# Causal attention between two feed-forward blocks: the probabilities of a group are summed in the group's own round

## The diff under test

VectorE adds the probabilities of group g in round g; before, it added those of group g+1 there. Within the round the order was: take of place 2g, two units, take of place 2g+1, third unit. It becomes: two units, take of place 2g, third unit, take of place 2g+1; in groups that begin with a diagonal unit only the first unit stands ahead of the first take. GpSimd, too, adds its unit in the group's own round, ahead of the masks of group g+1; its six units are others (5, 11, 14, 23, 29, 32 instead of 8, 11, 14, 20, 23, 32), again six full ones. The job that makes V of chunk 1 for the next pair moves from place 23 to place 19, that is from the round of the denominators of chunk 1 to that of chunk 2, in both cases behind them. In the last pair the three units of the last group are added in the last round instead of the one before.

```diff
--- before.py
+++ after.py
@@ -61,7 +61,7 @@
     DIAGS, SUMS = len(diag_rank), sum(len(e[1]) for e in UNITS_OF)
 
 
-    POOL_SUMS = (8, 11, 14, 20, 23, 32)
+    POOL_SUMS = (5, 11, 14, 23, 29, 32)
 
 
 
@@ -74,8 +74,8 @@
 
     JOBS = [
         (10, "den", 3, 0), (11, "WT", 0, 1), (12, "K", 3, 1), (13, "out", 3, 0), (14, "Q", 3, 1), (15, "V", 3, 1),
-        (16, "K", 2, 1), (17, "V", 2, 1), (18, "den", 2, 0), (20, "K", 1, 1), (21, "out", 2, 0), (22, "den", 1, 0),
-        (23, "V", 1, 1), (24, "K", 0, 1), (25, "out", 1, 0), (26, "den", 0, 0), (27, "V", 0, 1), (28, "Q", 2, 1),
+        (16, "K", 2, 1), (17, "V", 2, 1), (18, "den", 2, 0), (19, "V", 1, 1), (20, "K", 1, 1), (21, "out", 2, 0),
+        (22, "den", 1, 0), (24, "K", 0, 1), (25, "out", 1, 0), (26, "den", 0, 0), (27, "V", 0, 1), (28, "Q", 2, 1),
         (29, "out", 0, 0), (30, "Q", 1, 1), (31, "WoT", 0, 1), (32, "Q", 0, 1),
     ]
     FIRST_JOBS = [(-1, "WT", 0, 0), (-1, "xa", 3, 0), (-1, "xa", 2, 0), (-1, "K", 3, 0), (-1, "Q", 3, 0),
@@ -788,19 +788,25 @@
             sum_squares(0)
             pool.wait_ge(y_turned, CHUNKS)
             pool.memset(yT[:, :], 0.0).then_inc(yT_cleared, 1)
-            def unit(pair, u):
+            def add_last(pair, g):
+                if G * g + 2 in POOL_SUMS:
+                    add_probs(pair, G * g + 2)
+
+            def mask_unit(pair, u):
                 if u in diag_rank:
                     mask(pair, u)
-                if u in POOL_SUMS:
-                    add_probs(pair, u)
 
             def round_of(pair, g, jobs):
-                if g + 1 < GROUPS or jobs is not LAST_JOBS:
-                    for u in range(G * (g + 1), G * (g + 2)):
-                        unit(pair + u // UNITS, u % UNITS)
+
+                add_last(pair + g // GROUPS, g % GROUPS)
+                units = range(G * (g + 1), G * (g + 2)) if g + 1 < GROUPS or jobs is not LAST_JOBS else ()
+                for u in units[:2]:
+                    mask_unit(pair + u // UNITS, u % UNITS)
+                for u in units[2:]:
+                    mask_unit(pair + u // UNITS, u % UNITS)
 
             for u in range(G):
-                unit(0, u)
+                mask_unit(0, u)
             for g in range(ROT):
                 round_of(0, g, FIRST_JOBS)
             with pool.Fori(0, PAIRS - 1) as p:
@@ -1017,9 +1023,12 @@
                             take(i, base, e, pair + 1 if e[3] else pair, chain + chain_before(jobs, i), first)
 
                 def add_unit(u):
-                    if u < UNITS or jobs is not LAST_JOBS:
-                        add_probs(pair + u // UNITS, u % UNITS)
-
+                    add_probs(pair + u // UNITS, u % UNITS)
+
+                diagonal = G * g % UNITS in diag_rank
+                add_unit(G * g)
+                if not diagonal:
+                    add_unit(G * g + 1)
                 if jobs is LAST_JOBS and g == GROUPS - 1:
                     norm_scale(6, late, True)
                     dve.scalar_tensor_tensor(shift_t[:, late], mv[:, late, 0], -1.0, scale_t[:, late], ALU.mult,
@@ -1027,10 +1036,10 @@
                 takes_at(2 * g)
                 if jobs is LAST_JOBS and g == GROUPS - 2:
                     ask_roots(late, True)
-                add_unit(G * (g + 1))
-                add_unit(G * (g + 1) + 1)
+                if diagonal:
+                    add_unit(G * g + 1)
+                add_unit(G * g + 2)
                 takes_at(2 * g + 1)
-                add_unit(G * (g + 1) + 2)
 
             def first_take(i):
                 take(i, 0, FIRST_JOBS[i], 0, chain_before(FIRST_JOBS, i), first=True)
@@ -1055,8 +1064,6 @@
             for i, e in enumerate(FIRST_JOBS):
                 if e[0] < 0 and i > XA2_JOB:
                     first_take(i)
-            for u in range(G):
-                add_probs(0, u)
             for g in range(ROT):
                 round_of(0, g, FIRST_JOBS, 0, 0, first=True)
             dve.wait_ge(yT_cleared, 1)
```

## The computation

```python
def _L0_attn_ref(x, Wq, Wk, Wv, Wo):
    SOFTCLAMP = 50.0
    SCALE = DH ** (-0.5)                       # H, DH = 16, 64
    q = jnp.einsum('bnd,fd->bnf', x, Wq).reshape(b, n, H, DH).transpose(0, 2, 1, 3)
    k = jnp.einsum('bnd,fd->bnf', x, Wk).reshape(b, n, H, DH).transpose(0, 2, 1, 3)
    v = jnp.einsum('bnd,fd->bnf', x, Wv).reshape(b, n, H, DH).transpose(0, 2, 1, 3)
    sim = jnp.einsum('bhid,bhjd->bhij', q, k) * SCALE
    sim = SOFTCLAMP * jnp.tanh(sim / SOFTCLAMP)
    causal = jnp.tril(jnp.ones((n, n), dtype=bool))
    sim = jnp.where(causal, sim, jnp.finfo(sim.dtype).min)
    attn = jax.nn.softmax(sim, axis=-1)
    out = jnp.einsum('bhij,bhjd->bhid', attn, v)
    out = out.transpose(0, 2, 1, 3).reshape(b, n, H * DH)
    return jnp.einsum('bnf,df->bnd', out, Wo)

x = L0_attn_x                                  # 1 x 2048 x 128
x = x + 0.5 * _L0_ffn_ref(_layernorm(x, axis=-1), L0_ffn_w_up, L0_ffn_w_down)
x = x + _L0_attn_ref(_layernorm(x, axis=-1), L0_attn_Wq, L0_attn_Wk, L0_attn_Wv, L0_attn_Wo)
x = x + 0.5 * _L0_ffn_ref(_layernorm(x, axis=-1), L0_ffn_w_up, L0_ffn_w_down)
```

## Where the time went without the edit

| what | value |
|---|---|
| median of 3 runs | 771.56 us (771.05 to 771.92) |
| profiled execution, its own time | 767.52 us |
| its span in the profile | 765.8 us |
| TensorE (PE) busy | 686.8 us, 90% |
| ScalarE (ACT) busy | 615.5 us, 80% |
| VectorE (DVE) busy | 567.0 us, 74% |
| GpSimd (POOL) busy | 250.5 us, 33% |

### One profiled run, no edit

How to read it: one execution, slowest core, us unless ns; L and a number is a source line. 1 busy time by engine, 2 the same in 40 slices (tenths; PEclk the granted TensorE clock), 3 DMA queues, 4 the chain that set the end, 5 groups by cost and what they waited for, 6 DMA issues and landing times.

```text
span 765.8 us, 13816 instructions
## 1 busy us (share of the span) xinstructions
PE 686.8 (90%) x4554; PEld 358.8 (47%) x4554; DVE 567.0 (74%) x847; ACT 615.5 (80%) x653; POOL 250.5 (33%) x175
## 2 busy tenths in 40 slices
PE   2968989999899989898989999998989898999776
PEld 2544545544445445444544444444544454454344
DVE  5356777886788678877788778877787788768863
ACT  3858897788787978789878978787878887899774
POOL 3321234414341432324342343142423324242231
PEclk9987999999999999999999999999999999999999
DMA  3000000000000000000000000000000000000001
GB/s 96 1 11 1 1 5 12 1 1 5 10 0 0 3 0 10 0 0 3 10 0 0 3 10 0 0 3 9 1 0 0 3 0 0 0 1 0 1 1 55
DMA packets 9524, 4.98 MB, mean 6 GB/s; under 512 B 672, under 2 KB 9376, under 8 KB 9504
## 3 DMA queue, kind: packets, MB, share of 16 engines
q1 hardware_dynamic: 8832, 4.20, 2.0%
q10 hardware_dynamic: 672, 0.52, 0.2%
HBM read 3.67 MB, written 1.05 MB: 6 GB/s over the span
## 4 chain that ended last, share of the span: by engine, by line
PE 31%; issue 19%; DVE 15%; POOL 10%; ACT 9%; DVEq 0%; ACTq 0%; POOLq 0%
PE psum L473 11%; PE psum L451 8%; POOL psums L786 7%; DVE psums L1009 6%; ACT clamped L654 5%; PE psum L404 4%; POOL probs L779 4%; ACT probs L668 3%; DVE psums L1007 3%; PE psum L410 2%; PE psum L434 2%; PE psum L342 1%; PE psum L429 1%; DVE rden L982 1%; DVE den_t L974 1%
## 5 line engine op out<-in xcount | busy, mean ns | idle before, releaser
L654 ACT ACTIVATE clamped<-psum 128x1024 f32<-128x1024 f32 (+1 forms) x288 | 269.1, 970 | 71.8 <-PE psum L451 71.3
L668 ACT ACTIVATE probs<-clamped 128x2048 f32<-128x2048 f32 (+2 forms) x200 | 272.3, 1366 | 26.1 <-ACT clamped L654 16.7
L1009 DVE TENSOR_TENSOR psums<-psums,probs 128x1024 f32<-128x1024 f32 (+3 forms) x240 | 252.1, 1050 | 17.0 <-POOL psums L786 4.7
L473 PE MATMUL psum<-probs,V 128*64 128x512 f32 (+3 forms) x1280 | 252.9, 533 | 0.0
L786 POOL TENSOR_TENSOR psums<-psums,probs 128x1024 f32<-128x1024 f32 x48 | 114.4, 2382 | 337.0 <-DVE psums L1009 337.0
L451 PE MATMUL psum<-Qs,K 64*128 64x512 f32 (+3 forms) x1920 | 220.4, 372 | 0.1
L451 PEld LDWEIGHTS psum<-Qs,K 64*128 64x128 f32 x1920 | 161.0, 185 | 70.7 <-issue 38.0
L473 PEld LDWEIGHTS psum<-probs,V 128*64 128x64 f32 x1280 | 90.4, 138 | 154.3 <-issue 151.7
L779 POOL TENSOR_TENSOR probs<-probs,causal 128x256 f32<-128x256 f32 (+1 forms) x96 | 105.5, 1120 | 106.6 <-ACT probs L668 105.8
L404 PE MATMUL psum<-xaT,WT 128*64 128x512 f32 x256 | 72.4, 647 | 25.9 <-DVE WT L961 14.4
L932 DVE CAST Qs<-psum 128x512 fp32r<-128x512 f32 x31 | 21.4, 692 | 56.5 <-PE psum L404 56.5
(11 more groups left out here) (101 smaller groups left out, 427.2 us busy)
## 6 DMA issues: line engine op xcount, KB each, us to landing
X<-in_L_attn_x_dram SPq DMA_DIRECT2D x4, 256.0 KB, 5.3
out_dram<-X SPq DMA_DIRECT2D x4, 256.0 KB, 2.4
raw_qkv<-in_L_attn_Wq_dram SPq DMA_DIRECT2D x8, 64.0 KB, 1.8
raw_qkv<-in_L_attn_Wk_dram SPq DMA_DIRECT2D x8, 64.0 KB, 1.9
raw_qkv<-in_L_attn_Wv_dram SPq DMA_DIRECT2D x8, 64.0 KB, 2.0
raw_o<-in_L_attn_Wo_dram SPq DMA_DIRECT2D x8, 64.0 KB, 1.9
w_up_nat<-in_L_ffn_w_up_dram ACTq DMA_DIRECT2D x1, 256.0 KB, 4.1
w_dn_nat<-in_L_ffn_w_down_dram ACTq DMA_DIRECT2D x1, 256.0 KB, 4.9
```

The source lines that it names most:

```text
L473: last = pe.matmul(o, V[:, jt, DH * a:DH * (a + 1)], probs[:, u % PBUF, a, col:col + width], start=first, stop=last_one)
L654: act.activation(clamped[:, u % CBUF, :, off:CH], S(u % G)[:, :, off:CH], ACT.Tanh, scale=SCALE / SOFTCLAMP).then_inc(clamp_done, 1)
L668: act.activation(probs[:, u % PBUF:u % PBUF + n, :, off:CH], clamped[:, u % CBUF:u % CBUF + n, :, off:CH], ACT.Exp, scale=SOFTCLAMP).then_ ...
L1009: dve.tensor_tensor(total, total, new, ALU.add).then_inc(summed, 1)
```

## Forecast, written ahead of the run

The prediction took TensorE to set the attention's pace, with 35.1 us of side-bank waits; 20.7 us (V, output) plus 7 us (WT) made 28 us, less 6 us, about 22 us off: 749 us, between 736 and 766.

## On the chip

Run time went down by 2.5%.

The changed kernel takes 751.27 us (median of four runs, 750.43 to 751.5) against 771.3 us (768.56 to 771.92) of the kernel before, run beside it: a ratio of 0.9745, with a 95% interval of 0.972 to 0.977.

A forecast was written before the change was run, and what follows sets the result against it.

The forecast's parts named there:

- The sum of 22 us: Whole kernel: 28 us off TensorE's path, less 6 us taken back, about 22 us gained.
- TensorE's waits for the side bank are the price: Attention: TensorE's visible waits are almost all for VectorE to empty the side bank, 35.1 us in all.
- the waits for V and for the output, 20.7 us, vanish: Attention: with sums moved ahead of the first take, waits of 10.4 and 10.3 us should nearly vanish.
- strongest counter-case: Denominator rounds: first takes behind two sums, TensorE waits about 1.5 us in several per pair, near 780 us; slower 0.11.
- the wait for WT halves: Round of the denominators: about 1 us of TensorE's 2.04 us wait for WT goes, 7 us over seven pairs.
- GpSimd's units change nothing: Attention sums: no work is removed, the same units are added and GpSimd keeps six full ones; no size given.
- What was taken back, 6 us: Single rounds turning to ScalarE's pace with three score slots, and the last pair's sums ending later: 6 us back.

## Afterwards

### Why the prediction was right, with terms that were not

**The main cause.** The gain of 20 us (ratio 0.9745, interval 0.972 to 0.977) comes from two moves that shorten TensorE's waits for VectorE to empty the one side bank, less one part of the change that costs. Summing a finished group, most of it ahead of the round's first take, alone took the kernel to 757.9 us (ratio 0.9845). Moving, besides, the job that makes V of chunk 1 out of the round of chunk 1's denominators brought that to 744.9 us (0.9660); without the moved sums the same move brought only 0.2% (767.5 us). GpSimd's new units then cost 6.4 us, 744.9 to 751.3.

The two moves do not need each other to shorten a pair: where the clock did not fall, they took 1.9 and 0.6 us off a pair of 81.3 us alone, and 2.8 us together. With only one of them, though, each pair keeps a wait of about 2 us, 2.04 us for the turned weights WT or 2.23 us for V, and TensorE's granted clock fell to 0.50 in five or three of the seven pairs of the profiled execution, at 1.7 us each. With both and the old units no wait in the loop was over 1.40 us, and the clock fell in none.

**Time and direction.** Forecast were 749 us, between 736 and 766; measured 751.3. The sum of 22 us came out as 20, from terms that partly cancel.

**That TensorE's waits for the side bank are the price** was right. They were 35.1 us of the trace before; of the three kinds only 5.0 us, for WT, are left.

**That the waits for V and for the output, 20.7 us, vanish** holds for the rows, not for the cause and not for the sum. The step that failed is that the new order does it all. With the moved sums alone the longest wait for V, in the round of the last K job, grew from 1.15 to 2.23 us: the take of V stood behind the denominators' chain and two diagonal sums that had moved into the same round. Only the other place of that job removed it. And 12.6 us came back, as the output projection now waits for K to be taken in two rounds of a pair, 0.38 and 1.42 us. That is the mechanism which the prediction named as its strongest counter-case, a first take that comes late behind sums, with the right size (1.5 us) but in one round of a pair rather than several. The prediction priced it with two full sums, 2.48 us; ahead of the wait of 1.42 us stand three additions that take 3.65 us while GpSimd applies masks, and 2.13 us in the next round, where it does not. That these 1.5 us make the wait is read from the rows; no run moved the masks.

**That the wait for WT halves** was under-sized: estimated at 1 us off 2.04, 7 us in all; measured 1.39 us off in a pair of the loop, 9.4 us in the sums of the waits.

**That GpSimd's units change nothing**, since six full ones stay six full ones, was wrong by 6.4 us. The order of the sums is fixed, so a unit on GpSimd, 2.4 us instead of VectorE's 1.2, holds up the next group's first sum. In one pair of the changed kernel VectorE waits 1.38 us for unit 29, and the take of K behind that sum is late for the output projection.

**The clock was left out.** Before, TensorE waited 2.04 us for WT once a pair; in two pairs of the profiled execution the granted clock then fell to 0.50, and the pair took 82.99 instead of 81.3 us. With no wait of over 1.43 us left in the loop, its pairs take 79.3 us and none is lengthened. In the spans this gave 3.4 of the 16.1 us. The medians differ by 20 us, and the runs before scatter from 767.4 to 771.9 us. A different number of such falls, 1.7 us each, fits that scatter and the mean granted clock that each run has on record: of the 36 runs of the kernel before beside the experiments, the 14 over 771 us all had 0.978, the 17 under 769 us had 0.979 to 0.988. Where in those runs the clock fell is not shown. The Trainium skill, page "TensorE: Matmul & The Clock Gate", section "What's actually happening", says that the watch over the activity runs freely and does not restart with the kernel. The trace agrees as far as the same wait of 2.04 us lowered the clock in two pairs and not in others.

**What was taken back, 6 us**, was guessed for ScalarE's pace and the end. The last pair with the end did become 3.5 us longer: the denominators of the last chunks wait 1.03, 1.55 and 2.73 us for sums that now come a round later. Not all of it is theirs: one stretch of the closing feed-forward part, from the matmul at 720.75 to that at 729.38, took 8.63 us instead of 6.56, since the clock there was 0.50 (720 to 725) and not 1.00; that is 2.1 of the 3.5 us, and whether the later sums brought it about is not shown. ScalarE's pace showed nowhere: ScalarE still waits 56.8 us for scores.

### What to carry to other kernels

Where one engine empties a single buffer between other work, put its deferrable work where the filler is busy elsewhere, and give that work data that is one stage old. Sums ahead of the takes, but of the stage that was just being made, took 1016.7 us (one run); sums of the finished stage, but in the old order, 778.8 us; both together 757.9 us, against 769.2 us of the kernel before beside them. Then look again at every round with two long items in it: moving one job out of such a round was worth another 13.0 us, about 6 us as shorter pairs and the rest, as far as the profiled executions show, because it removed the last wait after which the clock fell. The same move alone brought 0.2%, so compare parts of a change in stretches in which the clock did not fall, too. A slower helper in a chain of fixed order is free only if the next link comes later than its end.

### What the runs showed of the hardware

Waits of TensorE of 1.89 to 2.25 us cost up to 1.7 us more than themselves, through the clock, and not each time. Of seven pairs the clock fell in two with a wait of 2.04 us (the kernel before), in five with the same wait (V of chunk 1 moved and nothing else), in three with one of 2.23 us (the moved sums alone) and in two with one of 1.89 us (the finished group summed in the old order). In the loops of the two kernels without such waits (the change, and the change with GpSimd's old units) no wait was over 1.43 us and no pair was lengthened.

A copy on VectorE from one on-chip buffer to another stretched while GpSimd was adding. In the timeline of the changed kernel, GpSimd's sum and VectorE's copy of `den_b`:

```profile
238.83 2.38 POOL L786 TENSOR_TENSOR psums<-psums,probs 128x1024 f32<-128x1024 f32 x1 [8.18 <-DVE psums L1015]
...
239.70 1.79 DVE L985 COPY den_b<-den_r 128x512 f32<-128x512 f32 x1
```

and with the old units, where GpSimd does not add in that round:

```profile
239.20 0.43 DVE L985 COPY den_b<-den_r 128x512 f32<-128x512 f32 x1
```

The copy takes 1.79 instead of 0.43 us and ends at 241.49, 0.28 us after GpSimd's sum (238.83 + 2.38 = 241.21). It is so once in each of the loop's seven pairs; with the old units all 32 of these copies take 0.43 us. The Trainium skill, page "SBUF — State Buffer", section "Terms", says that VectorE and GpSimd share a pair of ports, held by one of them for a whole instruction while the other is blocked. The copy's row agrees with that. Not every instruction stretched: the transpose that overlaps the start of the same sum took 0.71 us, as it did without it. Additions stretched as well: beside GpSimd's masks three of them took 3.65 us instead of 2.13.
